# Small matmuls on a constant matrix at five places of the token tiles' first part

**Trace summary.** One profiled execution on the slowest core, in us unless ns is written; L12 is line 12 of the kernel. 1 busy time (PEld: TensorE's weight loads), 2 busy tenths in 40 slices (PEclk: granted clock), 3 DMA queues, 4 the chain that ended last, 5 costly groups with the idle time before them and its releaser, 6 DMA issues.

```text
span 1135.1 us, 14864 instructions; the slowest of 8 cores (1125.4 to 1135.1 us)
## 1 busy us (share of the span) xinstructions
PE 1071.8 (94%) x4920; PEld 483.3 (43%) x4920; DVE 696.0 (61%) x773; ACT 106.4 (9%) x196; POOL 270.3 (24%) x248
## 2 busy tenths in 40 slices
PE   0579999989999999999999999999999999999998
PEld 0234444434444444444444444444444444444443
DVE  2366987877777558655865586548654865485001
ACT  3465671000000000000000000000000000000000
POOL 2245441030222121212221122121221221222110
PEclk9879999999999999999999999999999999999999
DMA  9999769999999989997999799978997999885222
GB/s 239 240 292 330 259 203 275 280 291 324 327 318 332 314 285 305 297 338 269 295 307 340 260 299 319 330 258 296 308 324 281 286 323 309 292 285 197 74 74 74
DMA packets 106267, 313.59 MB, mean 276 GB/s; under 512 B 12112, under 2 KB 13264, under 8 KB 106192
## 3 DMA queue, kind: packets, MB, share of 16 engines
q1 hardware_dynamic: 64800, 234.98, 62.5%
q10 hardware_dynamic: 37008, 67.19, 17.2%
q0 software_dynamic: 4384, 10.49, 5.8%
HBM read 285.34 MB, written 33.55 MB: 281 GB/s over the span
## 4 chain that ended last, share of the span: by engine, by line
PE 73%; DMA 14%; DVE 6%; issue 3%; POOL 2%; ACT 1%; SPq 0%; DVEq 0%; ACTq 0%; POOLq 0%
PE PS L775 67%; DMA STG<-wf 6%; DMA STG<-mask 3%; PE PS L727 3%; PE PS L785 2%; DVE STG L590 2%; POOL R L343 1%; DMA XN<-xs 1%; DMA STG<-xs 1%; DMA WR<-wqk 1%; DVE WR L603 1%; DVE MS L573 1%; DVE XN L548 1%; DMA STG<-wa 1%; PE PS L745 0%
## 5 line engine op out<-in xcount | busy, mean ns | idle before, releaser
L775 PE MATMUL PS<-WR,XN 128*128 128x512 bf16 x4096 | 909.3, 379 | 9.1 <-DVE WR L603 6.6
L775 PEld LDWEIGHTS PS<-WR,XN 128*128 128x128 bf16 x4096 | 400.5, 98 | 494.6 <-issue 15.8
L603 DVE TENSOR_TENSOR WR<-STG 128x1024 bf16<-128x1024 f32 x128 | 185.8, 1451 | 37.3 <-DMA STG<-wf 25.4
L413 POOL TENSOR_TENSOR XR<-XR,R 128x512 f32<-128x512 f32 x74 | 106.4, 1455 | 364.8 <-DMA XR<-xr 364.8
L590 DVE TENSOR_TENSOR STG<-STG,BME 128x1024 f32<-128x1024 f32 x128 | 172.1, 1345 | 21.3 <-DMA STG<-wa 20.0
L573 DVE TENSOR_REDUCE MS<-STG 128x16 bf16<-128x1024 int32 (+1 forms) x122 | 144.9, 1208 | 58.2 <-DMA STG<-mask 57.7
L413 POOL TENSOR_TENSOR R<-R 128x512 f32<-128x512 f32 x54 | 80.6, 1493 | 272.9 <-DMA R<-xr 272.9
L610 DVE TENSOR_TENSOR XR<-PS,XR 128x512 f32<-128x512 f32 x74 | 50.9, 689 | 146.3 <-PE PS L785 146.0
L727 PE MATMUL PS<-WR,XN 128*128 128x512 bf16 x512 | 124.5, 403 | 13.3 <-DVE XN L548 11.8
L610 DVE TENSOR_TENSOR R<-PS,R 128x512 f32<-128x512 f32 x54 | 37.1, 687 | 97.5 <-PE PS L785 97.5
L727 PEld LDWEIGHTS PS<-WR,XN 128*128 128x128 bf16 x512 | 52.6, 105 | 78.0 <-issue 27.2
(11 more groups left out here) (53 smaller groups left out, 235.4 us busy)
## 6 DMA issues: line engine op xcount, KB each, us to landing
STG<-wa SPq DMA_DIRECT2D x128, 512.0 KB, 7.3
STG<-wf SPq DMA_DIRECT2D x128, 512.0 KB, 8.6
STG<-mask SPq DMA_DIRECT2D x122, 512.0 KB, 11.2
XN<-xs SPq DMA_DIRECT2D x38, 512.0 KB, 15.3
XR<-xr ACTq DMA_DIRECT2D x74, 256.0 KB, 8.7
out<-XR ACTq DMA_DIRECT2D x74, 256.0 KB, 7.4
R<-xr ACTq DMA_DIRECT2D x54, 256.0 KB, 7.7
out<-R ACTq DMA_DIRECT2D x54, 256.0 KB, 7.0
```

Source lines behind the costliest of these rows:

```text
L413: g.tensor_tensor(xres(j), xres(j), bias_c(c), op=ALU.add)\
L603: v.tensor_tensor(WR.ap()[:, (u % RING) * 1024:(u % RING + 1) * 1024], stage(("w", c, j)), stage(("W", c, j)), op=ALU.add)\
L775: return t.matmul(bank(j % 7), xn[:, ti, u % NJ, two, :], wc[:, u % RING, two, :], start=(u % NJ == 0 and two == 0), stop=False)
```

**Timings so far.**

- Time, median of 3 runs (lowest to highest): 1138.53 us (1137.96 to 1138.98)
- Profiled execution, slowest core (core 3): 1135.1 us span; cores 1125.4 to 1135.1 us
- TensorE busy: 1071.8 us, 94%
- VectorE busy: 696.0 us, 61%
- GpSimd busy: 270.3 us, 24%
- ScalarE busy: 106.4 us, 9%
- DMA: mean 276 GB/s
- TensorE's clock granted, mean over the span, core 3: 0.985

**Task.**

```python
def _layernorm(x, axis=-1, eps=1e-5):
    m = jnp.mean(x, axis=axis, keepdims=True)
    v = jnp.var(x, axis=axis, keepdims=True)
    return (x - m) / jnp.sqrt(v + eps)

# data (8, 2048, 4096), weight (4096, 4096), mask the same shape in 32x32 blocks
def _L0_attn_ref(data, mask, weight, bias):
    ...
    bm = mask.reshape(Nb, BH, Kb, BW).sum(axis=(1, 3)) > 0
    wb = weight.reshape(Nb, BH, Kb, BW) * bm[:, None, :, None].astype(weight.dtype)
    return jnp.einsum('bsk,nk->bsn', data, wb.reshape(N, K)) + bias

# E, DK, R = 8, 32, 16
def _L0_ffn_ref(x, W, b, Wq, Wk, A, Bm):
    result = jnp.einsum('bsi,oi->bso', x, W) + b
    q = jnp.einsum('bsi,ni->bsn', x, Wq).reshape(Bt, S, E, DK)
    k = jnp.einsum('bsi,ni->bsn', x, Wk).reshape(Bt, S, E, DK)
    scores = jnp.einsum('bsed,bsed->bse', q, k) / math.sqrt(DK)
    w = jax.nn.softmax(scores, axis=-1)
    h = jnp.einsum('bsi,eri->bser', x, A)
    combined = jnp.einsum('bse,bser,eor->bso', w, h, Bm)
    return result + combined

xn = _layernorm(x, axis=-1)
x = x + _L0_attn_ref(xn, mask, weight, bias) + _L0_ffn_ref(xn, W, b, Wq, Wk, A, Bm)
```

**Modification.** The float32 matrix `qm_sb` is read as 128 x 256 bf16. Matmuls of its first 128 columns with all 256 are put into TensorE's program, with results in bank 5 that nothing reads: 40 at the start, once the third piece of x has landed; 42 behind the statistics product ahead of piece (0,0); 46 behind the one ahead of (1,0); 40 ahead of the one before (3,3); and 24 ahead of the one before (0,7).

```diff
--- before.py
+++ after.py
@@ -39,6 +39,8 @@
 ON_ACT = [2, 2, 2, 2, 2, 2, 2, 2, 2, 1, 2, 2, 2, 2, 2, 1]
 STAIR = [(0, 0, 4), (1, 0, 4), (0, 4, 5), (1, 4, 5), (0, 5, 7), (1, 5, 7), (2, 0, 7), (3, 0, 7), (0, 7, 8), (1, 7, 8), (2, 7, 8), (3, 7, 8)]
 JOINED_BEFORE = {(0, 0): [0], (1, 0): [1], (0, 6): [2], (1, 6): [3], (3, 3): [4], (0, 7): [5], (4, 4): [6], (5, 5): [7], (6, 3): [8], (7, 3): [9], (8, 4): [10], (9, 4): [11], (10, 3): [12], (11, 5): [13], (12, 5): [14], (13, 7): [15]}
+WARM_BEFORE_JOIN = {(0, 7): 24, (3, 3): 40}
+WARM_BEHIND_JOIN = {(0, 0): 42, (1, 0): 46}
 H_PARTS_BEHIND = [0, 0, 0, 1, 2, 1, 0, 1, 1, 1, 0, 1, 0, 0, 0, 0]
 Q_STEP = [5, 6, 7, 8, 9, 9, 10, 11, 12, 13, 14]
 V_STEP = [6, 7, 8, 9, 10, 11, 12, 13, 14, 15]
@@ -256,6 +258,7 @@
 
         return ap.rearrange("p (s two) -> p two s", two=2)
 
+    warm_sb = qm_sb.ap().bitcast(BF16)
     junk = WH.ap()[:, 1024:2048]
 
     def bme(c):
@@ -785,12 +788,21 @@
                 t.matmul(bank(j % 7), WH.ap()[:, ti * 128:(ti + 1) * 128], bmt_c(c),
                          start=False, stop=True).then_inc(S["p_acc"], 1)
 
+            def warm(n):
+
+                for _ in range(n):
+                    t.matmul(bank(5)[:, 0:256], warm_sb[:, 0:128], warm_sb, start=True, stop=True)
+
             t.wait_ge(S["c_qm"], 16)
+            t.wait_ge(S["st%d" % SLOT["x", 2]], 16)
+            warm(40)
             n_h = 0
             for ti, first, end in STAIR + [(i, 0, 8) for i in range(4, NT)]:
                 for piece in range(first, end):
+                    warm(WARM_BEFORE_JOIN.get((ti, piece), 0))
                     for r in JOINED_BEFORE.get((ti, piece), ()):
                         join_stats(r)
+                    warm(WARM_BEHIND_JOIN.get((ti, piece), 0))
                     gen(ti, piece)
                 if end == 8:
                     for _ in range(H_PARTS_BEHIND[ti]):
```

**Outcome.** About level: a run takes 0.31% more time than it did.

The changed kernel took 1142.0 us, the kernel before on the same chips 1139.17 us: ratio 1.0031, 95% interval 1.0023 to 1.0039, so 3.5 us slower (2.6 to 4.4). The profiled execution's slowest core has a span of 1140.5 us.

A forecast was written before the change was run, and what follows sets the result against it. Bound by turns: TensorE waits behind loads up to about 61 us, is busy from 120 us. 4.4 - 2.8 - 0.3 = +1.3 us on 1138.5 gives 1139.8 us, 1136.5 to 1142.6 in 8 of 10 cases.

The forecast's parts named there:

- the 24 matmuls ahead of tile 5's statistics product: Before (0,7): 2.6 us inside a 3.52 us wait, keeping the clock up; products behind save 2.8 us, statistics product 0.3 us.
- the first 128 matmuls: Groups of 40, 42, 46 in early waits of about 6 to 8 us; GpSimd wait before 60.98 us remains; gain 0.
- The 40 matmuls: Before (3,3), no idle time: add 4.4 us ahead of the statistics product at 73.28 us, which releases ScalarE; all passes on.
- The delay passes to the end: From 120 us TensorE is busy 19.87 us of 20, so delay stays unless loads at 200 to 240 us absorb it.
- The other side: Clock up behind 60.98 us: 44 products take 9.7 instead of 12.04 us; gain up to 5 us, 1133.5 us; faster by over 0.2%: 0.17.

**Why the forecast missed: the cost was right, the credit too large, and one term not nothing.**

The forecast was 1.3 us slower, most likely within 0.2%; the kernel is 3.5 us slower (2.6 to 4.4, 0.31%). Two steps failed: the 24 matmuls ahead of tile 5's statistics product were to give back 3.1 us and gave 2.0 us on the mean of the cores, and the first 128 matmuls were put at nothing and cost 0.5 us by the traces, 1.0 to 1.9 us by the timed runs. The main cause of the slowdown is the group of 40 matmuls ahead of tile 4's statistics product. It stands where TensorE has no idle time, and as TensorE takes its matmuls in the order of the program, that product is held up by 4.37 us (core 3); ScalarE can't start tile 5's statistics until it is done, and everything behind follows. Three measurements bear it out, taken from the ratios to the kernel before: with these 40 as the only addition the kernel was 0.41% slower than it (4.7 us); with only them taken out of the change it was 0.39% faster than the changed kernel (4.4 us); and with the same 40 moved one wait earlier, into idle time, 0.45% faster (5.1 us) at an unchanged number of matmuls.

**The 40 matmuls, forecast at 4.4 us on the path: right.** They took 4.37 us on core 3, and the distance from tile 3's to tile 4's statistics product grew from 11.95 to 16.37 us on the mean of the cores.

**The delay passes to the end: borne out as far as it is timed.** Between the statistics products of tiles 6 and 15 there are 80.9 us in all eight kernels profiled (the two compared here and six variants of them), so a delay at tile 6 is still there at tile 15. In the change it is 2.8 us from tile 0 to 15, and 3.5 us (2.6 to 4.4) in the timed runs. Behind tile 15 one profiled execution of each kernel can't settle the rest: from there to the end a core needs 960.8 us before and 962.9 us after the change on the mean of the cores, but the other six kernels spread from 960.8 to 964.6 us as well. At 200 to 240 us the granted clock was 0.96 or 0.97 on seven of eight cores of the changed kernel and on two before (1.00 on the others). Whether that belongs to the change or to the one execution stays open.

**The 24 matmuls ahead of tile 5's statistics product, forecast to give back 3.1 us: right in kind, too large.** The forecast was read from core 3 alone. There the wait of 3.52 us ends with the clock down, and with the 24 the time from tile 5's to tile 6's statistics product fell by 3.0 us, from 11.96 to 8.93 us, as forecast. On cores 2 and 4 a wait as long ends with the clock still up. In the kernel before, the same stretch of core 3 and then of core 2 (us, busy us and count on TensorE, its weight loads, VectorE, ScalarE and GpSimd, granted clock, DMA share, GB/s):

```profile
82.00:84.00 2.00, 2.00 (x6) 0.69 (x5) 1.63 (x4) 1.91 (x3) 1.25 (x2) 0.50 1.03 328
```

```profile
82.00:84.00 2.00, 2.00 (x11) 0.88 (x10) 1.37 (x3) 2.00 (x4) 2.00 (x3) 1.00 0.98 344
```

At clock 0.50 (1.2 GHz) 6 products start in 2 us, at 1.00 (2.4 GHz) 11. Core 2's timeline of before has the wait and then the full pace:

```profile
79.17 0.36 PE L714 MATMUL PS<-SMALL,qm_sb 128*128 128x8 f32 x2 [3.55 <-ACT WH L434]
79.39 3.61 PE L727 MATMUL PS<-WR,XN 128*128 128x512 bf16 x16
```

Where the clock had not fallen there was nothing to save. From tile 5's to tile 6's statistics product the cores of the kernel before need 8.9 to 12.0 us, 10.94 us in the mean; with the 24 matmuls all eight cores of the changed kernel need 8.92 or 8.93 us. The credit is 2.0 us by the traces; the timed ratios of kernels with and without the 24 differ by 0.19% and 0.25%, 2.2 and 2.8 us. The Trainium skill (TensorE: Matmul & The Clock Gate, "What's actually happening") says that the number of matmuls at half clock at the start of a kernel varies from run to run of the same kernel. These rows are no start of a kernel and show no second run; what they show is such a variation between the cores of one execution.

**The first 128 matmuls, forecast at exactly nothing: wrong.** It was argued that the wait for GpSimd ahead of tile 3's statistics product hides all that comes before. (These 128 are the 40 at the start, the 42 behind tile 0's and the 46 behind tile 1's statistics product; the waits of before that the last two groups fall into are 5.63 and 6.14 us long on core 3, a little under the 6 to 8 us of the forecast.) The wait is still there (5.59 us on core 3 of the changed kernel, 6.34 us before), but what ends it comes later. In the four kernels with all 128, that product comes 39.04 to 39.33 us behind tile 0's, in the three without them 38.57 to 38.69 us. With these 128 as the only addition the kernel was 0.17% slower, 1.9 us (0.6 to 3.4); with only them taken out of the change it was 0.09% or 1.0 us faster than the changed kernel, less than the intervals of the two ratios. The cause of this part isn't settled. What the traces show is that on the mean of the cores the time from the issue of tile 2's third piece to VectorE's first statistics instruction on its fourth rose from 14.5 to 14.9 us (14.5 to 14.6 us in the kernels without these 128, 14.9 to 15.1 us in those with them), and that tile 1's statistics product came 13.8 us behind tile 0's instead of 13.2 us. Ahead of it the last four products with tile 0 took 1.65 to 1.87 us, at half clock, on six of the eight cores of the changed kernel, and before on one core (1.61 us), against 1.02 us at the full clock. From tile 2's to tile 3's statistics product all eight kernels need 9.4 to 9.5 us, so the delay is there at tile 2's already. With the 42 and 46 alone the loss was 0.07% (from 0.02% faster to 0.17% slower), too small to say which of the three groups brings it.

**The account.** In the mean of the traces, tile 0 to tile 15: 4.4 us for the 40, minus 2.0 us for the 24, plus 0.5 us for the first 128 makes 2.9 us; 2.8 us are seen. By the timed kernels: 4.4 to 4.7 us, minus 2.2 to 2.8 us, plus 1.0 to 1.9 us, makes 2.6 to 4.4 us; 3.5 us was measured. The forecast had 4.4 - 3.1 + 0 = 1.3 us.

**The other side, a clock that stays up behind tile 3's statistics product and the 40 hidden in a wait: did not occur in the change.** The 44 products there took 10.97 us on core 3 (9.66 us at the full clock), since nothing keeps TensorE busy in that wait. (In the kernel before the clock of core 3 didn't fall in that wait, as the description of its profile has it, but ahead of it: it is 0.80 at 52 to 53 us and 0.50 at 53 to 54 us, with TensorE busy throughout.) When the 40 were put into just that wait, they did hide, and the kernel was 0.14% faster than before (0 to 0.28%). Half of the cores then ran the 44 products at full clock; two had the clock down again for most of them, after 3.01 and 3.02 us without work.

**What to carry to other kernels.**

Matmuls that only keep the clock up belong in front of an instruction that the timeline shows waiting, no longer than that wait; in an in-order queue they otherwise hold up the product that another engine waits for, by their full duration. Price the clock that they save as the mean over the cores, since one core's trace shows one outcome of several. And don't book early filler work at zero because a later wait seems to swallow it: look at what ends that wait, and measure it alone.

**What the runs showed of the hardware.**

A wait of 3.5 us ahead of the same product left the clock up on two cores and down on six in one execution of the kernel before, and down on seven of eight with the 40 matmuls ahead of tile 4's statistics product alone. In the kernel with the 40 moved ahead of tile 3's statistics product, waits of 2.92 to 3.02 us ended with the clock down on four cores (for 3.4 us on two of them, 6.8 us on the other two), and waits of 0.80 to 1.58 us left it up on the other four.
